# Two-layer self- and cross-attention block on eight cores: layer 1's second scores ahead of the maximum, x summed in PSUM, new orders and 29 dummy products

### Which function is being tuned?

```python
def layer(x, ctx, p):                       # x (4, 256, 128), ctx (4, 256, 96)
    h = layernorm(x, ln1_g, ln1_b)
    x = x + mha(h, h, sa_wq, sa_wk, sa_wv, sa_wo)      # 16 heads
    h = layernorm(x, ln2_g, ln2_b)
    x = x + mha(h, ctx, ca_wq, ca_wk, ca_wv, ca_wo)    # 16 heads
    h = layernorm(x, ln3_g, ln3_b)
    return x + mlp(h)       # layer 0: (a * gelu(gate)) @ w2; layer 1: gelu(h @ w1.T) @ w2.T
# layer 0: head width 64 (1024 attention columns), no q/k/v biases
# layer 1: head width 8 (128 attention columns), with biases
# mha: softmax(q k^T * d**-0.5) v, then the output projection and its bias
# out = layer1(layer0(x, ctx), ctx)
```

### Which lines change?

- The second scores of layer 1 become a task of their own, `F`, which starts the accumulation in PSUM without the maximum, in three groups of blocks (`SECOND`). `E` then adds only the negative maximum, one block at a time, and signals each block, so that `X` waits for one block. In unit 4 the combination of the two partial maxima is a separate VectorE task, `M`.
- In units 4 and 5 and in the MLP of layer 0, x is added by a product with the identity in PSUM (`r`, and the first product of `down` in layer 0), both halves of `o` go to one bank, and the `add` (or `down`) of VectorE is gone. The statistics are read from PSUM; ScalarE copies the sum to SBUF (`xc`), and `z` waits for this copy.
- All four orders are new, with other assignments of copies and normalizations to engines. There are 29 `warm` products instead of 20, four of them near the start of the kernel. `k50` and `v50` of layer 1 move into layer 0, and `P40` goes from ahead of `up01`/`down01` to behind them.

```diff
 ORDER = {
     "pe": """
-        ln00 ln01 k00 q00 q01 k01 P00 q02 v03 k02 q03 P01 k11 k03 P02 T00 v00 v01 T01 v11 P03 P10 T02 T03 v10 v13 T04
-        v02 k10 T05 P11 P12 T06 T07 PV00 PV01 o00 o01 T10 P13 T11 T12 ln10 T13 q20 q21 T14 T15 k13 P20 P21 T16 T17 k12
-        PV10 PV11 o10 o11 P22 P23 T20 T21 ln11 v12 q30 T22 T23 q31 T24 T25 P30 P31 T26 T27 PV20 PV21 P32 o20 o21 P33 T30
-        T31 ln20 T32 T33 gate00 up00 T34 T35 T36 down00 PV30 T37 ln30 o30 PV31 warm00 warm00 q40 o31 k40 warm00 P40 ln21
-        warm00 warm00 v40 gate01 up01 down01 k50 ln31 warm00 v50 k41 P41 warm00 v41 E40 E41 E42 E43 PV40 PV41 PV42 PV43
-        o40 o41 warm40 warm40 warm40 warm40 ln40 warm40 warm40 warm40 q50 warm40 P50 P51 E50 E51 E52 E53 PV50 PV51 PV52
-        PV53 o50 o51 warm50 warm50 ln50 warm50 warm50 warm50 up10 up11 down10
+        warm00 ln01 warm00 ln00 warm00 warm00 q00 k00 v00 v03 q03 P00 k01 q01 q02 k02 P01 k03 v01 P02 T00 T01 k11 v02
+        P03 T02 k12 T03 P10 PV00 T04 T05 k13 T06 T07 P11 P12 PV01 T10 T11 o00 o01 k10 T12 v11 T13 P13 ln10 v13 q20 v12
+        T14 T15 q21 P20 P21 T16 T17 PV10 PV11 P22 P23 T20 o10 o11 v10 T21 T22 k50 ln11 T23 T24 q30 T25 T26 q31 T27 P30
+        P31 PV20 PV21 P32 o20 o21 P33 T30 warm00 warm00 T31 ln20 T32 v50 gate00 T33 T34 up00 T35 T36 down00 T37 PV30
+        PV31 o30 o31 ln30 warm00 warm00 warm00 k40 ln21 warm00 q40 gate01 up01 warm00 down01 P40 ln31 warm00 warm00 k41
+        warm00 warm00 v41 v40 P41 F40 F41 E40 E41 E42 E43 F42 E44 E45 E46 E47 PV40 PV41 PV42 PV43 r40 o40 o41 warm40
+        warm40 warm40 warm40 warm40 ln40 warm40 warm40 warm40 q50 P50 warm40 P51 F50 E50 E51 F51 E52 E53 F52 E54 E55 E56
+        E57 PV50 PV51 PV52 PV53 r50 o50 warm50 o51 warm50 warm50 ln50 warm50 warm50 up10 up11 down10
     """,
...
     "dve": """
...
-        N33 S35 add20 N34 add21 stat20 S36 z20 S37 ln20 N35 T32 N36 T33 T34 up00 T36 down00 N37 stat30 z30 ln30 add30
-        q40 add31 stat21 z21 ln21 S40 v40 S41 S42 up01 down01 stat31 z31 ln31 S43 v50 S44 S45 S46 v41 S47 V40 V41 add40
-        add41 stat40 z40 ln40 q50 S50 S51 S52 S53 S54 S55 S56 S57 V50 V51 add50 add51 stat50 z50 ln50 down10
...
+        N22 S24 S25 S26 N23 N24 add10 add11 stat11 z11 N25 S27 ln11 N26 T23 T24 N27 q30 S30 S31 q31 N30 S32 S33 N31 N32
+        S34 S35 add20 add21 stat20 S36 N33 N34 z20 S37 ln20 N35 N36 T31 T32 v50 N37 T33 T34 up00 stat30 add30 z30 add31
+        stat21 ln30 z21 ln21 q40 up01 stat31 S40 z31 S41 ln31 S42 S43 v41 v40 S44 S45 S46 M41 M42 M40 S47 M43 V40 V41
+        stat40 z40 ln40 down01 q50 S50 S51 S52 S53 S54 S55 S56 S57 V50 V51 stat50 z50 ln50 down10
...
@@ -141,8 +144,10 @@
         return [("side_ready", "pe", 1), ("qk_hi", "act", 1), ("qk_lo", "dve", 1)]
     if kind == "P":
         return [("scores_ready", "pe", 1)]
+    if kind == "S" and u == 4:
+        return [("max_done", "dve", 1) if i < 4 else ("part_max", "dve", 1)]
     if kind == "S":
-        return [("max_done", "dve", 1)] + ([("probs_ready", "act", 1)] if u < 4 else [("part_max", "dve", 1)] if u == 4 and i >= 4 else [])
+        return [("max_done", "dve", 1)] + ([("probs_ready", "act", 1)] if u < 4 else [])
     if kind == "PV":
         return [("pv_done", "pe", 1)] + ([("o_copied", "act", 1)] if u < 4 else [])
     if kind == "v":
@@ -159,9 +166,11 @@
         "id": [("ident2_ready", "pool", 1)],
         "o": [("side_ready", "pe", 1)],
         "add": [("x_ready", "dve", 1)],
+        "r": [],
+        "xc": [("x_copied", "act", 1)],
         "warm": [],
         "gate": [("side_ready", "pe", 1 + i if u == 0 else 1), ("gelu", "act", 4)],
-        "down": [("side_ready", "pe", 1), ("x_ready", "dve", 1)],
+        "down": [("side_ready", "pe", 1)] + ([("x_ready", "dve", 1)] if u == 1 else []),
     }[kind]


@@ -175,7 +184,7 @@


 BANK1 = {("gate", 0, 1): 4, ("ln", 4, 0): 0, ("q", 5, 0): 1, ("ln", 5, 0): 0, ("up", 1, 0): 1, ("up", 1, 1): 2, ("down", 1, 0): 0,
-         ("o", 4, 0): 6, ("o", 4, 1): 7, ("o", 5, 0): 6, ("o", 5, 1): 7}
+         ("o", 4, 0): 6, ("o", 4, 1): 6, ("o", 5, 0): 6, ("o", 5, 1): 6}
 WARM1_BANK = 3


@@ -194,12 +203,13 @@
         return ("v_ready",) if u < 2 else ("v1_ready",)
     if kind == "up":
         return ("act0_ready",) if u == 0 else ("act1_ready",)
-    return {"gate": ("gelu",), "down": ("x_ready",), "o": ("x_ready",), "PV": ("o_copied",)}[kind]
+    return {"gate": ("gelu",), "down": ("x_copied",), "o": ("x_ready",), "PV": ("o_copied",)}[kind]


 def release_task(task):

-    return ("add",) + task[1:] if task[0] == "o" else task
+    kind, u, i = task
+    return ("add", u, i) if kind == "o" else ("xc", 3, i) if task in (("down", 0, 0), ("down", 0, 1)) else task


 class Counts:
@@ -230,7 +240,11 @@
     u, b = divmod(g, BLOCKS)
     if (kind == "P" and u >= 4) or (kind == "PV" and u < 4):
         return (kind, u, b // 4)
-    return (kind, u, b // 2 if kind in ("PV", "P", "E") else b)
+    return (kind, u, b // 2 if kind in ("PV", "P") else b)
+
+
+
+SECOND = {4: ((0, 1, 2, 3), (4, 5), (6, 7)), 5: ((0, 1), (2, 3), (4, 5, 6, 7))}


 def heads1_of(i):
@@ -367,9 +381,10 @@
         def nth(signal, *task):
             return counts.at[signal.name, task]

-        def x_update(n, tt):
-
-            return ("down", 0, tt) if n == 3 else ("add", UNITS.index({1: (0, 0, tt), 2: (0, 1, tt), 4: (1, 0, 0), 5: (1, 1, 0)}[n]), 1)
+        def sum_of(n, tt):
+
+
+            return ("down", 0, tt) if n == 3 else ("o", n, 1)

         def h_of(n, tt):

@@ -630,27 +645,42 @@
                                     last = mm(o[n][:, j * w:(j + 1) * w], q1[r:r + SLOT, copy, :], k1[cross][r:r + SLOT, keys],
                                               start=True, stop=True, tile_position=(r, 0))
                         last.then_inc(scores_ready, 1)
-                    elif kind == "E":
-                        g = BLOCKS * u + 2 * i
+                    elif kind == "r":
+
+
+                        pe.wait_ge(exp_ready, nth(exp_ready, "X", u, 3))
+                        pe.wait_ge(x_bias, nth(x_bias, "z", u - 1, 0))
+                        mm(banks[BANK1["o", u, 0]][:, 0:D], ident, X[:, 0, :], start=True, stop=False)
+                    elif kind == "F":
                         cross = UNITS[u][1]
-                        pe.wait_ge(ident2_ready, 1)
-                        if (u, i) == (4, 1):
+                        blocks = SECOND[u][i]
+                        pe.wait_ge(q1_last, nth(q1_last, "q", u, 0))
+                        if (u, i) == (4, 0):
+
+                            pe.wait_ge(k1_ready, nth(k1_ready, "k", 4, 1))
                             for x in counts.last_sides:
                                 released(x)
-                        heads = heads1_of(i)
-                        for n in range(2):
-                            group, copy = heads[2 * n]
-                            pe.wait_ge(max_done, nth(max_done, "S", u, 4 + group if u == 4 else 2 * i + n))
-                            b = score_bank_of(g + n)[:, :].rearrange("p (t j c) -> p t j c", t=TT, j=2)
-                            for j in range(2):
-
-                                mm(b[:, :, j, :], neg_max1[:, cross, group, copy + j:copy + j + 1].to_broadcast([P, P]), ident2[:, :, :], start=(j == 0), stop=False)
+                        for n in blocks:
+                            if u == 4 and i:
+                                pe.wait_ge(part_max, nth(part_max, "S", 4, n))
+                            elif u == 5:
+                                pe.wait_ge(max_done, nth(max_done, "S", 5, n))
                         for tt in range(TT):
-                            for n in range(2):
-                                group, copy = heads[2 * n]
+                            for n in blocks:
+                                group, copy = n % 4, 2 * (n // 4)
                                 r = SLOT * group
-                                last = mm(score_bank_of(g + n)[:, tt * S:(tt + 1) * S], k1[cross][r:r + SLOT, tt * P:(tt + 1) * P],
-                                          q1[r:r + SLOT, copy:copy + 2, :], start=False, stop=(tt == 1), tile_position=(r, 0))
+                                mm(score_bank_of(BLOCKS * u + n)[:, tt * S:(tt + 1) * S], k1[cross][r:r + SLOT, tt * P:(tt + 1) * P],
+                                   q1[r:r + SLOT, copy:copy + 2, :], start=(tt == 0), stop=False, tile_position=(r, 0))
+                    elif kind == "E":
+                        cross = UNITS[u][1]
+                        group, copy = i % 4, 2 * (i // 4)
+                        pe.wait_ge(ident2_ready, 1)
+                        pe.wait_ge(max_done, nth(max_done, "M", 4, group) if u == 4 else nth(max_done, "S", 5, i))
+                        b = score_bank_of(BLOCKS * u + i)[:, :].rearrange("p (t j c) -> p t j c", t=TT, j=2)
+                        for j in range(2):
+
+                            last = mm(b[:, :, j, :], neg_max1[:, cross, group, copy + j:copy + j + 1].to_broadcast([P, P]), ident2[:, :, :],
```

(69 more changed lines are left out.)

### What does the profiler show before the change?

One profiled execution on the slowest core, in us unless ns is written; L12 is line 12 of the kernel. 1 busy time (PEld: TensorE's weight loads), 2 busy tenths in 40 slices (PEclk: granted clock), 3 DMA queues, 4 the chain that ended last, 5 costly groups with the idle time before them and its releaser, 6 DMA issues.

```text
span 149.1 us, 3301 instructions; the slowest of 8 cores (140.0 to 149.1 us)
## 1 busy us (share of the span) xinstructions
PE 129.8 (87%) x1224; PEld 106.7 (72%) x1224; DVE 85.6 (57%) x226; ACT 77.4 (52%) x218; POOL 45.3 (30%) x62
## 2 busy tenths in 40 slices
PE   0399899999999999999999999569999966998483
PEld 0269585689989997999888879458666755666382
DVE  0656696959474939985899246644400274843620
ACT  3046889989569776986794321600232200068011
POOL 2406448563845025624961202020000002000110
PEclk9999999999999999999999999965555699999959
DMA  5899999200000000000000000000000000000000
GB/s 92 218 306 260 384 314 309 98 0 4 0 0 4 0 0 7 0 7 0 0 4 0 0 0 7 0 0 0 4 0 0 0 0 4 0 0 4 0 0 18
DMA packets 3567, 7.63 MB, mean 51 GB/s; under 512 B 416, under 2 KB 1600, under 8 KB 3424
## 3 DMA queue, kind: packets, MB, share of 16 engines
q1 hardware_dynamic: 3040, 6.59, 14.6%
q10 hardware_dynamic: 400, 0.44, 1.5%
q0 software_dynamic: 112, 0.39, 1.0%
HBM read 7.36 MB, written 0.07 MB: 50 GB/s over the span
## 4 chain that ended last, share of the span: by engine, by line
PE 65%; DVE 13%; POOL 6%; ACT 5%; DMA 4%; issue 4%; SPq 1%; DVEq 0%; ACTq 0%
PE bank L652 8%; PE bank L664 6%; PE bank L618 6%; PE bank L690 6%; PE bank L713 6%; PE bank L647 5%; DMA wqk_sa_f<-in_wqk_sa 4%; PE bank L725 4%; PE bank L577 3%; POOL probs L471 3%; PE bank L630 3%; PE bank L495 2%; ACT probs L777 2%; PE bank L735 2%; POOL rstd L444 2%
## 5 line engine op out<-in xcount | busy, mean ns | idle before, releaser
L471 POOL TENSOR_TENSOR probs<-probs,rd 128x512 f32<-128x512 f32 x27 | 27.7, 1041 | 29.3 <-DVE rd L898 29.3
L777 ACT ACTIVATE probs<-bank,neg_max 128x256 f32<-128x256 f32 x64 | 29.6, 479 | 3.8 <-DVE neg_max L894 3.7
L894 DVE TENSOR_REDUCE neg_max<-bank 128x2 f32<-128x512 f32 (+1 forms) x40 | 26.0, 682 | 3.9 <-PE bank L618 3.1
L797 ACT ACTIVATE probsT<-bank 128x512 f32<-128x512 f32 x16 | 8.7, 594 | 27.7 <-PE bank L652 27.7
L444 POOL TENSOR_TENSOR rstd<-ve,half_neg 128x1 f32<-128x1 f32 x10 | 5.5, 550 | 57.9 <-DVE ve L839 57.9
L664 PE MATMUL bank<-consts,probs 128*128 128x128 f32 x128 | 18.0, 277 | 0.5 <-DVE probsT L910 0.2
L664 PEld LDWEIGHTS bank<-consts,probs 128*128 128x128 f32 x128 | 14.1, 141 | 3.4 <-issue 2.1
L690 PE MATMUL bank<-probsT,v 128*64 128x128 f32 x256 | 15.1, 275 | 0.0
L690 PEld LDWEIGHTS bank<-probsT,v 128*64 128x64 f32 x256 | 13.9, 137 | 0.7 <-issue 0.3
L777 ACT ACTIVATION_READ_ACCUMULATOR probs<-bank,neg_max 128x1 f32 x64 | 13.5, 212 | 0.0
L713 PE MATMUL bank<-wo_s,o_un 128*128 128x128 f32 x80 | 11.2, 285 | 2.5 <-DVE o_un L923 2.5
(11 more groups left out here) (104 smaller groups left out, 246.4 us busy)
## 6 DMA issues: line engine op xcount, KB each, us to landing
wo_s<-in_wo SPq DMA_DIRECT2D x1, 1024.0 KB, 14.8
wqk_sa_f<-in_wqk_sa SPq DMA_DIRECT2D x3, 256.0 KB, 6.6
wv_sa_s<-in_wv_sa SPq DMA_DIRECT2D x1, 512.0 KB, 8.6
wq_ca_s<-in_wq_ca SPq DMA_DIRECT2D x1, 512.0 KB, 12.7
w_0s<-in_w SPq DMA_DIRECT2D x1, 512.0 KB, 15.9
wo_s<-in_wo SPq DMA_DIRECT2D x1, 512.0 KB, 10.8
w_1s<-in_w SPq DMA_DIRECT2D x2, 256.0 KB, 10.1
v<-in_wk_ca SPq DMA_DIRECT2D x1, 384.0 KB, 10.8
```

Of the source, the lines that this page charges most:

```text
L471: nc.gpsimd.tensor_tensor(probs[:, g % PROBS_SLOTS, :, :], probs[:, g % PROBS_SLOTS, :, :], rd[:, g % SLOTS, :].unsqueeze(2).to_broadcast( ...
L777: last = fn(probs[:, g % PROBS_SLOTS, j, :], score_bank_of(g)[:, j * S:(j + 1) * S], ACT.Exp, bias=neg_max[:, g % SLOTS, j:j + 1], accum_o ...
L797: fn(probsT[:, g % SLOTS, :, :].rearrange("p a b -> p (a b)"), score_bank_of(g)[:, :], ACT.Exp).then_inc(exp_ready, 1)
L894: nc.vector.tensor_reduce(minus, scores, AX.X, ALU.max, negate=True).then_inc(max_done, 1)
```

### How fast was the old version?

| | |
|---|---|
| time, median of 3 runs | 151.13 us (150.58 to 151.17) |
| profiled execution, time | 150.9 us |
| profiled execution, span of the slowest core (core 0) | 149.1 us |
| spans of the 8 cores | 140.0 to 149.1 us |
| granted TensorE clock of the 8 cores, mean | 0.920 to 0.988 |
| busy share on core 0: TensorE, VectorE, ScalarE, GpSimd | 87%, 57%, 52%, 30% |
| chain that ended last, by engine | TensorE 65%, VectorE 13%, GpSimd 6%, ScalarE 5%, DMA 4%, issue 4% |

### What happened to the run time?

Run time went down by 7.6%.

The changed kernel takes 139.78 us (median of 4 runs, 139.12 to 142.87), the kernel before 151.12 us beside it: a ratio of 0.9242, with an interval of 0.9201 to 0.9283.

What follows compares the result with a forecast made beforehand. Bound: TensorE's clock in layer 1. Core 7's 140.0 us less 1 (unit 4), 0.5 (unit 5) and 1 (additions) gives 137.5; 1.8 outside the span makes 139.3; 1.5 for the clock makes 140.8 us, range 136.5 to 148.5.

Steps and rivals of the forecast that it cites:

- the clock carries the sum: Layer 1: TensorE's clock sets the end; with full clock kept or quickly regained, the slowest core gains up to 9.1 us.
- P40 and the dummies in the gap do it: Last layernorm of layer 0: P40 and more dummy products put into TensorE's idle gap; most cores may then keep full clock.
- the rest: Smaller gains beside the clock: unit 4 net 1 us, unit 5 0.5 us, four additions leaving the chain 1 us.
- The estimated loss of 1 us from the maxima: Layernorm chain ahead of z31 and ln31: VectorE's S40 and S41 now stand inside it, estimated at 1 us lost.
- the 2 us of lead: Unit 4: F lets about 2 us of TensorE's 7.5 us of work run under the maxima.
- Unit 5 and the additions: Unit 5, bound by the same products, gains 0.5 us; four additions of 0.29 us leave the chain, 1 us.
- such a core: A core that behaves like core 7 of the kernel before: 137.5 us of span, 139.3 us with 1.8 us outside.
- The allowance of 1.5 us: Added to 139.3 us for a slowest core of eight that still loses a little to the clock.

### Why was the prediction right, and where its reasons fell short?

**The main cause.** Most of the gain is TensorE's clock in layer 1. In the kernel before, TensorE idled 1.85 us ahead of the transpose (`ln31`) of layer 1's first layernorm, and on all eight profiled cores the granted clock then fell to 0.50 (1.2 GHz). On five it was back after 3.4 to 6.8 us; on three it stayed down until 118 to 119 us, and these took 146.9 to 149.1 us, the five 140.0 to 142.6 us. In the changed kernel no profiled core is below 1.00 from 84 to 130 us, and the slowest takes 137.3 us. From the end of layer 0's last down projection to the end of the span, core 0 before took 53.7 us; with that gap filled by dummy products, cores of the kernel before that kept full clock took 44.5 us. So the clock cost core 0 9.2 us. In the changed kernel the same stretch took 41.5 us on core 0, which lost 0.9 us to a late fall, and 40.6 us on core 3, which lost none. So about 8 of the 11.8 us between the slowest cores are clock (9.2 - 0.9), 3.9 us (44.5 - 40.6) are less work and waiting on the path of layer 1, and layer 0 takes back 0.4 us on this core.

**That the clock carries the sum: right.** The forecast was that the slowest core would move to the one that recovered, up to 9.1 us, and that is what happened: 139.78 us measured against 140.8 us predicted.

**That P40 and the dummies in the gap do it: only in part.** The prediction gave the clock to these alone (P40 is the first half of unit 4's scores). With eight dummies in that gap and nothing else changed, the kernel before took 146.46 us instead of 152.19 us: the fall at 98 us was gone on every profiled core, one of them fell later, behind waits of 0.45 and 0.23 us for the maxima, and 3 of 32 cores had a long fall (a mean clock of 0.955 or less) instead of 28 of 56. With P40 and its maxima moved into the gap alone it took 151.82 us; a wait of 0.99 us opened behind it, ahead of the second half of the scores. And the changed kernel with P40 and all dummies in place, but unit 4's second scores behind the maxima, took 151.42 us, no faster than before. Nor does the gap have to be closed once the second scores run ahead of the maximum: with P40 taken out of it again TensorE idled 1.90 us there on all eight profiled cores, only two of them fell behind it, for less than 4 us, and none of 32 had a long fall (145.38 us). The gap starts the fall in the kernel before; how long a fall lasted differed with the form of unit 4 behind it.

**That the second scores ahead of the maximum are "the rest", worth 1 us net: the step that failed.** With them in the same pairs of blocks and on the same chip, the kernel took 141.52 us ahead of the maxima and 151.42 us behind them: 9.9 us. (In both, the slowest profiled core had also waited some 3 us for a weight load.)

A part is less waiting: from the end of the down projection of layer 0 to the end of unit 4's PV product (probabilities times values), the core that kept full clock behind the maxima took 16.5 us, and ahead of them it was 13.9 us. Against the kernel before, core 7 took 111.46 - 94.78 = 16.7 us there and core 3 after 110.17 - 96.24 = 13.9 us, 2.8 us less; 0.7 of the 2.8 us is core 7's own short stay at half clock, since the kernel before with the gap filled took 16.0 us at full clock. That leaves 2.1 us instead of 1.

The estimated loss of 1 us from the maxima (`S40`) inside the layernorm chain was too large: from the end of that projection to the next transpose it was 2.3 us before and after. In the changed kernel VectorE is still at `S40` when GpSimd has the factor for the layernorm, and takes it up 0.4 us later, which eats the removed addition (0.29 us); in the kernel before with P40 and its maxima moved and the addition kept it was 2.3 us too.

The larger part of the 9.9 us is the clock: behind the maxima TensorE idles 1.89 us right ahead of the second scores, seven of eight cores fell and stayed at half, and the same stretch took them 21.2 to 22.7 us; nine products of ones in this wait, with everything else as it was, brought the time to 144.77 us and no core fell for long. The prediction counted the 2 us of lead as time saved and not as idle time closed, although it had named idle time as the cause one paragraph earlier.

The Trainium skill, "TensorE: Matmul & The Clock Gate", section "HAM oscillation — how this bites in real kernels", describes waits for DMA between bursts of products that take the clock down each time. This case's traces agree in kind, with waits for VectorE, but not in "each time": behind the wait of 1.89 us one core of eight kept full clock, and behind that of 1.90 us six did.

**Unit 5 and the additions: near in size.** The prediction had 0.5 us for unit 5 and 1 us for the additions. From unit 5's first transpose to that of the last layernorm core 7 before took 134.33 - 116.30 = 18.0 us, core 3 after 131.19 - 114.33 = 16.9 us; from PV of unit 4 to unit 5's first transpose it was 4.8 and 4.2 us. Together 1.9 us against the 1.5 us of the prediction, whose additions ahead of layer 1's first layernorm are in the 2.3 us above. The chain after has no addition between the output projection and the statistics; copying x (ScalarE) runs beside them:

```profile
111.36 0.71 PE L743 MATMUL bank<-wo_s,o_un 128*128 128x128 f32 x4 [0.53 <-DVE o_un L964]
...
112.11 0.30 DVE L874 BATCH_NORM_STATS2 stats<-bank 128x6 f32<-128x128 f32 x1 [0.80 <-PE bank L743]
112.45 0.18 DVE L876 BATCH_NORM_AGGREGATE mv<-stats 128x2 f32<-128x6 f32 x1
112.45 0.28 ACT L828 ACTIVATE x_res<-bank 128x128 f32<-128x128 f32 x1 [3.47 <-DVE stats L874]
```

This is the timeline of core 0 after, around the end of unit 4.

**Layer 0: left out of the sum, and it costs.** The last down projection of layer 0 ends at 95.3 us before and 96.2 us after (medians of the eight cores): the new orders with two products of layer 1 moved in take 0.9 us more. From core 7 before to core 3 after the sum closes: 140.0 + 1.5 (layer 0, 94.78 against 96.24 us) - 0.7 (core 7's half clock) - 2.1 (unit 4) - 0.7 (to unit 5's transpose) - 1.2 (unit 5 and its output) = 136.8 us, the span of core 3. The prediction had 137.5 us for such a core. That this is so near is partly luck: the missing 1.5 us of layer 0 hid most of what unit 4, unit 5 and the clock gave beyond their terms.

The new order also puts `v00` and `v03` ahead of the first scores, so that they can meet a late DMA. In the profiled execution of the changed kernel three cores waited 0.85 to 1.78 us for the weights of v, in that of the kernel before none. With unit 4's scores in pairs ahead of the maxima, one of eight cores waited 3.07 us for them at 11 us, ended layer 0 between 3 and 4 us late, and, at full clock in layer 1, was the slowest core at 140.1 us beside seven at 135.6 to 137.0 us. In five of the seven profiled executions with this order the slowest core is one that waited 1.9 to 3.1 us for these weights.

**The rest of the clock.** The allowance of 1.5 us for what the clock would still cost was close to what the medians leave: core 3's 136.8 us and 1.8 us make 138.6 us, and 139.78 us were measured. But the clock is only one of the reasons. One profiled core fell at 131 us, in the last layernorm, where TensorE idles again, and was the slowest at 137.3 us. In another execution of the changed kernel the slowest core took 138.0 us at a mean clock of 1.000; the late DMA may be the reason there, which isn't shown. How the 1.2 us divide wasn't measured.

**What stays open.** In every profiled execution in which the second scores run ahead of the maxima the clock comes back within about 4 us once it is down, and on most cores that fall inside unit 4 it stays down until PV where they run in pairs behind them. The runs show this difference on many cores; which property of the products ends a fall wasn't separated. The kernel before with nothing changed but the second scores moved ahead of the maxima wasn't run, so how much they would give without P40, the dummies and the new orders isn't known.

### To carry to other kernels

List the waits of TensorE on the critical path by length before pricing a change, and ask of each moved product which of them it closes or opens; a product that can start without the value it will be combined with (here by adding the maximum last in PSUM) fills such a wait with real work. Look at the granted clock of every core, not of one: here it separated equal cores by 9 us. Filling one opening may give half of the gain (5.7 us with dummy products) or nothing (0.4 us with P40 moved, which opened the next wait), so try the fillers alone and all but one. And look at when each core's first loads land: an order that asks for one of them earlier can make a core late at full clock.

### What did the runs show of the hardware?

- TensorE idle times of nearly one length had different outcomes: behind 1.85 us (kernel before) eight of eight profiled cores went to half clock, behind 1.89 us (second scores behind the maxima) seven of eight, behind 1.90 us (changed kernel, P40 out of the gap) two of eight. The fall came between 0.3 us ahead of the restart and 2.6 us after it; the same program kept full clock on other cores of the same execution.
- Half clock lasted 10 us and more with TensorE busy all the time: in the kernel before, core 0 was busy all of the time at 0.50 from 102 us on, and came back only at 118 us.
- Consecutive groups of 32-row products in different row groups overlap even when they are issued as separate pairs: 16 rows of the trace took 1.17 us, 8 rows alone 1.13 us. The Trainium skill, "TensorE: Matmul & The Clock Gate", section "Part 3: Packing small matmuls — row/col tiling", has products in different row groups run concurrently; the trace agrees.
- Four dummy products at the start didn't speed up the first projections: these eight products took 3.75 us before and after, at a granted clock of 1.00 both times.
